# Destination counts from blocks of 32 edges, and a sum over 18 products as five woven additions

**Profile.** The page is one execution under the profiler, slowest core; times in us unless marked ns, Lnnn a source line. Parts: engine busy times, 40 slices in busy tenths (PEclk is TensorE's granted clock), DMA queues, the critical chain, the costliest instruction groups (busy, mean ns, idle before and its releaser), DMA issues. The chain is left out here.

```text
span 8130.3 us, 69566 instructions
## 1 busy us (share of the span) xinstructions
PE 1236.7 (15%) x5571; PEld 1007.0 (12%) x5571; DVE 3441.4 (42%) x9405; ACT 790.6 (10%) x2379; POOL 5915.4 (73%) x5920
## 2 busy tenths in 40 slices
PE   0000370000000000220000000000033333333336
PEld 0000240000000000220000000000033333333333
DVE  9985695444444444572222222222223333333332
ACT  0000371111111111110000000000000000000001
POOL 7887436777777777627777777777577777777776
PEclk9996795555555555665555555555555555555555
DMA  1011003333333333312222222222122222222221
GB/s 53 16 25 46 14 0 110 123 125 123 125 123 125 123 125 123 102 38 49 50 50 49 50 49 50 50 50 50 35 61 63 63 62 63 62 62 63 62 62 43
DMA packets 369617, 552.98 MB, mean 68 GB/s; under 512 B 119437, under 2 KB 219917, under 8 KB 367952
## 3 DMA queue, kind: packets, MB, share of 16 engines
q1 hardware_dynamic: 198162, 364.93, 12.1%
q0 software_dynamic: 171136, 186.18, 11.7%
q10 hardware_dynamic: 288, 1.57, 0.1%
HBM read 218.74 MB, written 330.35 MB: 68 GB/s over the span
## 5 line engine op out<-in xcount | busy, mean ns | idle before, releaser
L1673 POOL DMA_INDIRECT G<-htab,win x1568 | 1585.6, 1011 | 602.2 <-issue 475.7
L1372 POOL DMA_INDIRECT G<-htab,win x1568 | 1591.9, 1015 | 530.4 <-issue 366.8
L1774 POOL DMA_INDIRECT G<-htab,win x1568 | 1584.1, 1010 | 478.4 <-issue 449.8
L1789 PE MATMUL bank<-We,attr 33*128 33x64 f32 x3136 | 764.3, 422 | 1477.3 <-DMA attr<-attrT 1475.5
L1789 PEld LDWEIGHTS bank<-We,attr 33*128 33x128 f32 x3136 | 696.9, 325 | 1544.8 <-issue 866.1
L1816 DVE TENSOR_TENSOR D<-G,bank 128x256 f32<-128x256 f32 x392 | 165.1, 421 | 1272.2 <-DMA G<-htab,win 1267.5
L1684 DVE COPY win<-row_src 128x4 int32 (+1 forms) x396 | 70.7, 179 | 1369.2 <-DMA G<-htab,win 1369.2
L1306 PE MATMUL bank<-ident,Wo 128*128 128x128 f32 (+1 forms) x4 | 1.4, 414 | 4263.9 <-PEq L1664 2130.4
L1394 DVE COPY win<-row_dst 128x4 int32 (+1 forms) x396 | 77.2, 196 | 1128.4 <-ACT G L1384 1128.4
L1406 DVE SCALAR_TENSOR_TENSOR Wo<-Wo,gate_dst,G 128x128 f32<-128x128 f32 x1568 | 543.3, 346 | 12.5
L1410 DVE SCALAR_TENSOR_TENSOR Wo<-Wo,gate_max,G 128x128 f32<-128x128 f32 x1568 | 542.3, 346 | 0.0
(11 more groups left out here) (314 smaller groups left out, 2950.9 us busy)
## 6 DMA issues: line engine op xcount, KB each, us to landing
r<-Wo SPq DMA_DIRECT2D x392, 512.0 KB, 2.9
r<-Wo SPq DMA_DIRECT2D x784, 128.0 KB, 1.9
G<-htab,win POOLq DMA_INDIRECT x4704, 2.5
attr<-attrT SPq DMA_DIRECT2D x392, 64.0 KB, 1.9
htab<-HY SPq DMA_DIRECT2D x6, 1568.0 KB, 5.2
type_sums<-HY SPq DMA_DIRECT2D x1, 6272.0 KB, 18.1
R<-r,win POOLq DMA_INDIRECT x294, 2.5
X<-x SPq DMA_DIRECT2D x1, 3136.0 KB, 19.8
```

What stands on the lines that cost most here:

```text
L1372: pool.indirect_dma_start(G[:, g, k, F:2 * F], None, htab[0], bass.IndirectOffsetOnAxis(win[:, g, k:k + 1], 0), bounds_check=NPAD - 1, oob ...
L1673: pool.indirect_dma_start(G[:, g, k, :], None, htab[1], bass.IndirectOffsetOnAxis(win[:, g, k:k + 1], 0), bounds_check=NPAD - 1, oob_is_er ...
L1774: pool.indirect_dma_start(G[:, g, k, :], None, htab[2], bass.IndirectOffsetOnAxis(win[:, g, k:k + 1], 0), bounds_check=NPAD - 1, oob_is_er ...
L1789: mm = pe.matmul(bank[b][:, k * F:k * F + F], attr[:, b, k * P:k * P + P], We[:, :], start=True, stop=True)
```

**Timings so far.**

| what | before |
|---|---|
| time, median of three (lowest to highest) | 8127.92 us (8127.45 to 8130.5) |
| the profiled execution, time and span | 8132.09 us, 8130.3 us |
| busy time over the span: GpSimd, VectorE, TensorE, ScalarE | 5915.4, 3441.4, 1236.7, 790.6 us |
| VectorE busy in 300 to 400 us, and in 1000 to 1050 us | 98.7 and 50.0 us |
| the sort's exchanges (L451, L452), 156 of each, mean over the kernel | 1473 and 1417 ns |
| a VectorE addition or subtraction of 98 elements (L749, L750) | 260 ns |
| tiles of the relations in 1000 to 1100 us | 33, thus 3.03 us each |
| ScalarE's evacuation of the transposes in that stretch (L1229) | 33 of 443 ns, 14.6 us busy |

**Task.**

```python
idx0, idx1 = edge_index            # src, dst
rel0, rel1 = edge_type, edge_type + 9
for l in range(3):                 # each pass starts from h, so that only the last one (l = 2) counts
    T = jnp.einsum('ne,reo->rno', h, weights[l])          # 18 products per node
    m = concatenate([T[rel0, idx0] + b[rel0], T[rel1, idx1] + b[rel1]])
    s = segment_sum(m, concatenate([idx0, idx1]), N)      # = sum over r of count[n, r] * T[r, n]
    hidden = where(cnt > 0, s / maximum(cnt, 1), 0)
x = x + hidden
# then: mean/max/min/std over incoming edges, a plain segment sum, and an edge network
```

**Change tried.** The destination side now works as the source side does: lanes are cut into 49 blocks of 32 edges, packed sums are made from the types in each block, a table of blocks is stored, and GpSimd gathers one row of 104 words per node. The rows are gathered while VectorE sorts, and VectorE counts in them between the chunks of the source gathers. The running counts, GpSimd's offsets, its counting and its second gather are gone. The splitting of the relation weights moves from GpSimd to ScalarE and VectorE, later in the same stage. In the relations one reduction over 18 products becomes five additions, with the next tile's two multiplications and the last tile's mean between them. Of the removed lines the diff shows only a few; the functions before stand above.

```diff
-        type_sums = nc.dram_tensor("type_sums", [EPAD, REL8], FP32).ap()
-        blocks = nc.dram_tensor("blocks", [N_BLK, ROW], FP32).ap()
+        dst_blocks, src_blocks = (nc.dram_tensor(f"{o}_blocks", [N_BLK, ROW], FP32).ap() for o in ("dst", "src"))
...
+            DT = tmp("DT", [P, DST_BLKS, ROW])
+            in_x = 56
+            dst_rows = (XF[:, 0:in_x * ROW].rearrange("p (m w) -> p m w", w=ROW), DT[:, 0:NT - in_x, :])
+            dst_is_lo = XF[:, 0:DST_BLKS * P // 2].bitcast(BF16).rearrange("p (b n) -> p b n", n=P)
+            dst_is_hi = XF[:, DST_BLKS * P // 2:DST_BLKS * (P + NT) // 2].bitcast(BF16).rearrange(
+                "p (b n) -> p b n", n=NT)
+            dst_kind = Z[:, LANE:2 * LANE].bitcast(I32).rearrange("p (b k) -> p b k", k=BLK)
...
-                    sp.wait_ge(off_added, REL8)
-                    sp.dma_start(type_sums.rearrange("(p j) r -> p (j r)", p=P), HY[:, :]).then_inc(ts_out, 16)
+                    sp.wait_ge(weighed, 2)
+                    sp.dma_start(dst_blocks.rearrange("(l b) w -> l (b w)", l=P),
+                                 DT[:, :, :].rearrange("p b w -> p (b w)")).then_inc(blocks_out, 16)
...
+                    sp.wait_ge(dst_read, in_x // (2 * CH))
+                    sp.wait_ge(dst_kept, 1)
+                    sp.dma_start(X[:, :, :], x3).then_inc(ldx, 16)
                     sp.wait_ge(keys_in, 32)
+                    sp.wait_ge(cut_v, 1)
+                    for h in range(2):
+                        sp.dma_start(W[h * F:h * F + F, :], w0[0:F, :]).then_inc(w_in, 16)
+                    for row in (0, 32, 64):
+                        sp.dma_start(B[row:row + 1, :], w0[F:F + 1, :]).then_inc(w_in, 16)
...
-                    split_weights(pool)
...
-                    def ask(j, q, index, rows, table, limit, arrived, before):
...
-                    behind(ask_edges, count)
...
-                    behind(ask_sums, keep)
                     pool.wait_ge(blocks_out, 16)
                     pool.wait_ge(blocks_found, 1)
+                    for m in range(NT):
+                        row = dst_rows[0][:, m, :] if m < in_x else dst_rows[1][:, m - in_x, :]
+                        pool.indirect_dma_start(row, None, dst_blocks,
+                                                bass.IndirectOffsetOnAxis(dst_blk_i[:, m:m + 1], 0),
+                                                bounds_check=N_BLK - 1, oob_is_err=True).then_inc(dst_in, 16)
+                    pool.wait_ge(blocks_out, 32)
+                    pool.wait_ge(blocks_found, 2)
...
+                    def hot(ids, nb, is_lo, is_hi):
...
+                        step(dve.tensor_tensor(is_lo, iota_p[:, :].unsqueeze(1).broadcast_to([P, nb, P]),
+                                               head_b[:, 0, 0:nb].unsqueeze(2).broadcast_to([P, nb, P]), ALU.is_equal))
...
+                        dve.tensor_tensor(is_hi, iota_p[:, 0:NT].unsqueeze(1).broadcast_to([P, nb, NT]),
+                                          head_b[:, 1, 0:nb].unsqueeze(2).broadcast_to([P, nb, NT]), ALU.is_equal
+                                          ).then_inc(heads_hot, 1)
...
+                    def weigh(o, table, codes, low, nb, kind):
+                        step(dve.tensor_scalar(kind, codes, low, 3, ALU.arith_shift_right, ALU.bitwise_and))
...
+                        step(dve.tensor_scalar(unit_i[:, 0:nb, :], kind, 6.0 * 2 ** 23, 127.0 * 2 ** 23, ALU.mult,
+                                               ALU.add))
...
+                        for g in range(2):
+                            step(dve.scalar_tensor_tensor(table[:, :, (1 + g) * BLK:(2 + g) * BLK], kind, float(g),
+                                                          unit[:, 0:nb, :], ALU.is_equal, ALU.mult))
+                        seen()
+                        step(dve.tensor_reduce(blk_sum_f[:, :, 0:nb], table[:, :, BLK:3 * BLK]
+                                               .rearrange("p b (g k) -> p g b k", g=2), AX.X, ALU.add))
...
+                        for k in range(4):
+                            step(dve.tensor_scalar(by_kind[:, k, :, 0:nb], blk_sum[:, :, 0:nb], 6 * k, 63,
+                                                   ALU.arith_shift_right, ALU.bitwise_and))
+                        seen()
+                        step(dve.tensor_tensor_scan(blk_run[:, :, :].rearrange("p r b -> p (r b)"),
+                                                    not_first[:, :, :].rearrange("p r b -> p (r b)"),
+                                                    blk_cnt[:, :, :].rearrange("p r b -> p (r b)"), 0.0, ALU.mult,
+                                                    ALU.add))
...
+                    def find(o, upto_psum, all_psum, found, found_i):
...
                     dve.wait_ge(hz, 2)
-                    step(dve.tensor_tensor(heads_is_lo[:, :, :], iota_p[:, :].unsqueeze(1).broadcast_to([P, 13, P]),
...
-                    scanned = []
...
-                                                     ALU.is_equal))
-                        dve.wait_ge(run, now)
-                        scanned.append(step(dve.tensor_tensor_scan(type_run[:, :, k], ones[:, 0:1].broadcast_to([P, TILES]),
-                                                                   is_type[:, k % 2, :], 0.0, ALU.mult, ALU.add)))
...
+                    step(dve.tensor_copy(DT[:, :, 0:BLK], dst_i.rearrange("p (b k) -> p b k", k=BLK)))
                     step(dve.memset(not_first[:, :, :], 1.0))
+                    step(dve.memset(blk_cnt[:, :, :], 0))
+                    step(dve.memset(last[:, :], -1))
+                    step(dve.tensor_copy(dst_head[:, 0:DST_BLKS], dst_i[:, ::BLK]))
                     seen()
                     step(dve.memset(not_first[:, :, 0:1], 0.0))
-                    step(dve.memset(last[:, :], -1))
-                    seen()
+                    hot(dst_head[:, 0:DST_BLKS], DST_BLKS, dst_is_lo, dst_is_hi)
+                    weigh(0, DT[:, :, :], type_i.rearrange("p (b k) -> p b k", k=BLK), 0, DST_BLKS,
+                          dst_kind[:, 0:DST_BLKS, :])
+                    find(0, bank[4][:, 0:NT], bank[5][:, 0:NT], dst_blk[:, :], dst_blk_i[:, :])
 
                     sort_keys(dve)
...
+                    def within(rows, limits, k, got, read):
+                        seen()
+                        step(dve.tensor_tensor(prod[:, 0:k, 2, :], rows[:, :, 0:BLK],
+                                               limits.unsqueeze(2).broadcast_to([P, k, BLK]), ALU.is_le))
+                        seen()
+                        dve.tensor_tensor(prod[:, 0:k, 0:2, :],
+                                          rows[:, :, BLK:3 * BLK].rearrange("p k (g e) -> p k g e", g=2),
+                                          prod[:, 0:k, 2:3, :].broadcast_to([P, k, 2, BLK]), ALU.mult
+                                          ).then_inc(read, 1)
+                        reads[read] = reads.get(read, 0) + 1
+                        dve.wait_ge(read, reads[read])
+                        step(dve.tensor_reduce(got, prod[:, 0:k, :, :], AX.X, ALU.add))
...
+                    def count_dst(c):
+                        w = 2 * CH
+                        nodes = slice(c * w, c * w + w)
+                        dve.wait_ge(dst_in, NT * 16)
+                        rows = dst_rows[0][:, nodes, :] if c * w < in_x else dst_rows[1][:, c * w - in_x:c * w - in_x + w, :]
+                        within(rows, node_n[:, nodes], w, dst_got[:, nodes, :], dst_read)
...
                     norm_n = [0]
                     for c in range(NCH):
                         count(c)
+                        if c < 3:
+                            count_dst(2 * c)
+                            count_dst(2 * c + 1)
+                        elif c == 3:
+                            count_dst(6)
+                            settle(dst_sums, dst_got, dst_blk[:, :], end_i, dst_kept, 2)
+                        elif c == 4:
                             src_gates()
+                        elif c in (5, 6):
+                            if c == 5:
+                                dve.wait_ge(ldx, 16)
+                            center(dve, normed, c - 5)
+                        elif c == 7:
                             ends(by_src)
+                        elif c in (8, 9):
+                            spread(dve, normed, c - 8)
+                            if c == 9:
+                                dve.memset(B, 0.0).then_inc(cut_v, 1)
+                        elif c in (10, 11):
+                            scale(dve, normed, c - 10)
+                        elif c == 12:
                             ends(by_dst)
                             for t, m in ((by_dst["same"], same_max), (by_dst["chain"], chain_max)):
                                 step(dve.tensor_scalar(m[:, :], t[:, :], 1.0, BIG, ALU.subtract, ALU.mult))
...
+                        elif c == 13:
+                            dve.wait_ge(cut_a, 6)
```

(100 more changed lines are left out.)

385 lines of the change are left out of this document (120 added, 265 removed).

**Predicted.** VectorE's queue was taken to bind until about 700 us, then GpSimd's one-by-one gathers, then VectorE again in the relations. Gains 20 + 92 + 43 - 3 + 37 + 2 = 191 us from 8128 gave 7937 us, range 7905 to 7975.

**Outcome.** New time over old: 0.9849, so faster.

| | before | changed |
|---|---|---|
| time, median (lowest to highest), four runs each | 8129.21 us (8127.45 to 8131.71) | 8007.56 us (8002.07 to 8010.24) |
| span of the profiled execution | 8130.3 us | 8007.4 us |
| ratio, with its 95% interval | | 0.9849 (0.9832 to 0.9866) |

What follows compares the result with a forecast made beforehand.

Steps and rivals of the forecast that it cites:

- The main cause of the gain: Sort: all 332 steps at 1.22 to 1.24 us once only gathers run on GpSimd, gain about 92 us.
- The head and the wait behind the sort: Head: block tables at 32 us replace running counts, gain 20 us; first source-gather wait of 61.2 us falls to 18, gain 43.
- The destination counting, the weight splitting and the node stage: Counting (about 25 us) falls into other waits of 69 us; splitting leaves about 3 us at the tail; node stage saves 2.
- the first failed step: Relations: five additions (1.9 us) replace the 2.14 us reduction; tile from 3.03 to 2.65 us, gain 37 us over 98 tiles.
- the second failed step: Later layers: the GpSimd gathers after 1,215 us stay as they are, no gain or loss.
- The rival: Relations and sort: dependent additions cost 0.65 us each (+134 us), gathers slow the sort (gain 36, not 92); about 8164 us; slower 0.03.

**Why the prediction named the right way and too large a gain.**

The kernel was forecast at 7937 us, in a range of 7905 to 7975, and took 8007.56. A gain of under 2%, as measured, had been given a chance of 0.01. Three terms held, two small ones came out 4 us short together, and two steps failed.

**The main cause of the gain, as forecast.** The largest part of the 122 us is the sort, 565.2 us before and 475.2 after, since GpSimd's arithmetic no longer runs beside it. In the kernel before an exchange of VectorE that starts beside one of GpSimd's additions of offsets takes 6.5 us and the next one, which starts as the addition ends, 1.2 us (timeline of the kernel before: start, duration; the first line is four additions in a row):

```profile
84.46 30.04 POOL L612 TENSOR_SCALAR HY<-HY,offset 128x1568 f32<-128x1568 f32 x4 [21.29 <-DVE offset L758]
...
85.00 6.15 DVE L473 TENSOR_TENSOR Z<-Z 128x1024 f32<-128x1024 f32 x1
91.07 1.21 DVE L474 TENSOR_TENSOR Z<-Z 128x1024 f32<-128x1024 f32 x1
92.32 6.49 DVE L473 TENSOR_TENSOR Z<-Z 128x1024 f32<-128x1024 f32 x1
98.73 1.21 DVE L474 TENSOR_TENSOR Z<-Z 128x1024 f32<-128x1024 f32 x1
```

With GpSimd's arithmetic beside the sort taken out of the kernel before (the additions given to ScalarE, the counting left out, the 196 gathers kept) the mean exchange fell from 1473 and 1417 ns to 1242 and 1228 ns, the sort to 477.2 us, and the time to 8022.73 us from 8147.4. The forecast of 92 us met 90. The Trainium skill, "SBUF — State Buffer", section "SBUF: two separate sides", says that VectorE and GpSimd share one pair of ports as an exclusive lock, which a VectorE operation with two SBUF inputs takes against a GpSimd operation that reads SBUF, the loser waiting for the whole instruction. The trace agrees in that single exchanges bear the whole cost, 6.15 and 6.49 us beside 1.21, instead of all being stretched evenly. Where the ports change hands can't be read from it: the first two long exchanges end at 91.15 and 98.81 us, 0.4 us before the recorded ends of the additions beside them (91.55 and 99.18).

**The head and the wait behind the sort, as forecast.** The block tables in place of eight running counts save 22.0 us (20 forecast). The first source gather no longer waits for GpSimd to fetch type sums and comes 49.3 us after the sort instead of 92.9, a gain of 43.6 us (43 forecast). Here too it is enough to take GpSimd's arithmetic away: with it taken out of the kernel before, and the gathers of type sums kept, the source gather came 49.3 us after the sort as well.

**The destination counting, the weight splitting and the node stage, 4 us short.** The forecast put the counting into VectorE's waits at no cost, took 3 us for the weight splitting and gave 2 to the node stage. The source gathers and the stretch behind them, in which all of this falls, take 4.9 us longer, so no gain of the node stage is seen. The counting did go into VectorE's waits for source rows, which fell by 71 us in all, 42.6 of them at the first wait.

**The relations, the first failed step.** The forecast put a tile at 2.65 us, from 3.03, and so the stage at a gain of 37 us; it gained 17.5. In the timelines a tile takes 3.06 us before, a little over the 3.03 got by counting tiles, and 2.88 in the changed kernel. The five additions cost what was forecast (1.96 us in all, as the sum of their means, against 1.9). The step that failed is that it counted VectorE as never idle in a tile and put the loop's jump at nothing. Before, no idle time is seen at the jump, behind a reduction of 2.14 us; now the jump follows an addition of 0.22 us, and VectorE stands idle for 0.39 us once in two tiles, 17.8 us in all. With the loop rotated, so that the long addition of 576 elements comes last before the jump, the idle time is gone and the relations take 262.6 us instead of 284.6; the kernel is then at 0.9821 (0.9805 to 0.9837) of the one before. That is a tile of about 2.64 us, as forecast for a VectorE that never waits. What stays open is that the same new relations alone, in the kernel before, take 274.7 us and not 284.6, with 13.0 us of that idle time.

**The later layers, the second failed step.** The forecast said that the GpSimd gathers after 1,215 us stay as they are. They do not: 4,704 gathers take 7 to 11 ns more each, and the three stages together 43.5 us more. The cause is that the change leaves GpSimd with no cast, copy, addition or subtraction ahead of its first gather. Before, it split the weights there and added offsets; now its first cast comes at 767.7 us, behind 196 gathers, and the gathers after it are slower (medians of 1010 ns ahead, 1021 and 1017 ns behind). The additions are not needed for it: with them and the counting taken off GpSimd and the splitting kept, the later layers have the median of the first (1013 ns in that execution). Three small operations (a cast, a subtraction, a copy) ahead of the first gather put every median back at 1010 ns and the time at 7969.28 us, while three fills in the same place left 1021 and 1017 ns and 8006.09 us. The old places in SBUF, 98 more gathers ahead and the two removed inputs were each given back to the changed kernel and left the gap, and the new relations alone did not bring it into the kernel before. Which of the three operations matters was not tried, and what inside GpSimd keeps the state is not shown. The Trainium skill, "GPSIMD Engine Reference", section 2.1 "Instruction dispatch", says that each of GpSimd's cores finds the entry for an instruction's kind in a table in software before it calls it. That the order of first use changes this search would fit what the runs show, but no run here shows it.

Between the forecast gain of 191 us and the 122.9 us between the two spans lie 68.1 us. The two failures are 43.5 + 19.5 = 63.0 of them, the counting and the node stage 3.9, and the stages between the layers, forecast as unchanged, 1.8; the head, the sort and the wait behind it differ from their terms by 2 us at most, against each other.

**The rival** that was named for a slower kernel, additions of 0.65 us each and gathers that slow the sort, is out on both counts: the additions take 0.22 to 0.79 us, 0.39 on the mean, and the sort is nearly as fast with gathers as without (1251 and 1240 ns beside gathers from 100 to 200 us, 1225 and 1219 ns without from 300 to 400 us).

**What to carry to other kernels.**

Look at GpSimd's arithmetic beside a long stretch of two-input VectorE work, also where GpSimd is not what the kernel waits for: without it the sort here became 90 us shorter, of 122 us in all. When a long instruction at the end of a loop is replaced by short ones, look for idle time at the jump, and let the loop end with the longest instruction. And where thousands of gathers are issued back to back, compare the median of a single one between the two traces, also in stages that the change does not touch, before calling them unchanged.

**What the runs showed of the hardware that was not expected.**

- The gathers' time on GpSimd depends on what it ran before: a median of 1010 ns where a cast, a subtraction and a copy came ahead of the first gather, and 1017 to 1021 ns in the later layers where they did not. Over 4,704 gathers that was 37 us of the time (8006.09 and 7969.28 us).
- Three traced executions have 3 ns more on the gathers of all stages (1013 ns in the first one and not 1010), which makes some 16 us. All three ran on the chip on which the kernel before took 8147.4 us, beside 8130.89 and 8136.62 on two others; but the changed kernel with the rotated loop had 1010 ns in a run of 7983.09 us on that chip, and its other three runs took 8001 to 8004. No trace of those slower runs was taken, so that they have the 3 ns is not shown.
- The jump of the VectorE loop costs 0.28 us (new relations alone) and 0.39 us (changed kernel) of idle time behind an addition of 0.22 us, and none that is seen behind one of 0.76 us or a reduction of 2.14 us.
- TensorE's granted clock does not explain the two misses: its mean was 0.99 of 2.4 GHz in the relations and 0.50 (1.2 GHz) in the three gather stages, in both kernels.
